# Product-key layer: TensorE works through its steps two at a time

## What was changed

TensorE goes through the steps in pairs: two `hidden`, two `build_plane`, two `outputs`. The two planes of a pair lie beside each other in the two banks of `ps_p`, which were half used, and ScalarE copies both with one instruction, after the second. ScalarE's other work in the turn is moved to fit: both Gelus after the copy, `exps` from step 3 to the pair that begins at step 2. VectorE and GpSimd have the order of before.

```diff
@@ -3298,7 +3298,7 @@
         upper = sb("upper", [P, EN])
         gap, total, inv = sb("gap", [P, PH, K8]), sb("total", [P, PH]), sb("inv", [P, PH])
         doubled = sb("doubled", [P, 3, 2, EN])
-        ps_p = ps("ps_p", [P, 2, 512])[:, :, 0:TC * J].rearrange("p h (j n) -> p h j n", j=J)
+        ps_p = ps("ps_p", [P, 2, 512]).rearrange("p h (j n) -> p h j n", j=J)
         ps_u = ps("ps_u", [P, 2, JS, P])
         ps_y = ps("ps_y", [P, 512])[:, 0:D]
         ps_sim = ps("ps_sim", [P, 2, 512])
@@ -3381,13 +3381,14 @@
             def build_plane(tile, k):
                 pe.wait_ge(s["first_ready"], tile * K + (k + 1))
 
-                after(pe, s["plane_kept"], tile * K + k)
+                if k % 2 == 0:
+                    after(pe, s["plane_kept"], tile * K + k)
                 wait(pe, s["second_ready"], tile * K + (k + 1))
                 for token in range(TC):
                     for half in range(2):
                         rows = slice(EN * half, EN * half + EN)
                         for part in range(W3):
-                            last = nc.tensor.matmul(ps_p[:, half, :, token], first[rows, k % 2, token, :],
+                            last = nc.tensor.matmul(ps_p[:, half, :, k % 2 * TC + token], first[rows, k % 2, token, :],
                                                     second_weighed[rows, k % 2, part, token, :],
                                                     start=(part == 0), stop=(part == W3 - 1))
                 last.then_inc(s["plane_ready"], 1)
@@ -3413,18 +3414,22 @@
                 last.then_inc(s["step_done"], 1)
 
             def turn(t, par, ahead, choose, build, finish):
-                for k in range(K):
+                for k in range(0, K, 2):
+                    pair = (k, k + 1)
                     if build:
                         if not finish and k == 0:
                             pe.wait_ge(units_loaded, 32)
-                        hidden(t + 1, k)
-                        build_plane(t + 1, k)
-                    if ahead and k == 3:
+                        for step in pair:
+                            hidden(t + 1, step)
+                        for step in pair:
+                            build_plane(t + 1, step)
+                    if ahead and k == 2:
                         similarities(t + 3)
                     if choose and k == 6:
                         turn_entries(t + 2)
                     if finish:
-                        outputs(t, k)
+                        for step in pair:
+                            outputs(t, step)
 
             similarities(0)
             all_turns(pe, turn)
@@ -3460,10 +3465,10 @@
                 if k == 0:
 
                     after(act, s["weighed"], tile * K + (2 - K))
-                act.wait_ge(s["plane_ready"], tile * K + (k + 1))
+                act.wait_ge(s["plane_ready"], tile * K + (k + 2))
                 nc.scalar.copy(
-                    plane[:, par].rearrange("p j (h n) -> p h j n", h=2)[:, :, :, TC * k:TC * k + TC],
-                    ps_p).then_inc(s["plane_kept"], 1)
+                    plane[:, par].rearrange("p j (h n) -> p h j n", h=2)[:, :, :, TC * k:TC * k + 2 * TC],
+                    ps_p).then_inc(s["plane_kept"], 2)
 
             def gelus(tile, k):
                 act.wait_ge(s["units_ready"], tile * K + (k + 1))
@@ -3472,19 +3477,22 @@
                 nc.scalar.activation(units[:, k], ps_u[:, k % 2], ACT.Gelu).then_inc(s["activated"], 1)
 
             def turn(t, par, ahead, choose, build, finish):
-                for k in range(K):
+                for k in range(0, K, 2):
+                    pair = (k, k + 1)
                     if build and not finish:
-                        gelus(t + 1, k)
+                        for step in pair:
+                            gelus(t + 1, step)
                     if build:
                         keep_plane(t + 1, 1 - par, k)
-                    if choose and k == 3:
+                    if choose and k == 2:
                         exps(t + 2)
-                    if ahead and k == 3:
+                    if ahead and k == 2:
                         keep_similarities(t + 3)
                     if choose and k == 6:
                         keep_entries(t + 2, par)
                     if build and finish:
-                        gelus(t + 1, k)
+                        for step in pair:
+                            gelus(t + 1, step)
 
             keep_similarities(0)
             all_turns(act, turn)
```

## The program it belongs to

```python
def _L1_ffn_ref(inputs, gamma, beta, w_q, keys, key_in, key_out):
    xn = (x - mu) * jax.lax.rsqrt(var + BN_EPS) * gamma + beta
    q = (xn @ w_q.T).reshape(b, n, 2, h, kd).transpose(2, 0, 1, 3, 4)
    sim = jnp.einsum('pbnhd,hkpd->pbnhk', q, keys)
    s, i = jax.lax.top_k(sim, k)                       # k = 8, for both halves of the key
    ...
    scores, pk = jax.lax.top_k(all_scores, k)          # 8 best of the 64 sums
    idx = jnp.take_along_axis(all_idx, pk, axis=-1)
    o = jnp.einsum('bnd,bnhkd->bnhk', inputs, key_in[idx])
    o = jax.nn.gelu(o, approximate=False) * jax.nn.softmax(scores, axis=-1)
    return jnp.einsum('bnhk,bnhkd->bnd', o, key_out[idx])
```

## Where the time went without the edit

| what | value |
|---|---|
| time, median of 3 runs | 3421.43 us (3409.99 to 3431.26) |
| the profiled execution: its own time, its span | 3403.72 us, 3401.8 us |
| TensorE busy over the span | 3199.0 us (94%) |
| first and last product that builds a plane (L3390), start | 1068.2 and 1701.2 us |
| TensorE busy between 1256 and 1340 us | 82.25 of 84 us |
| VectorE busy between 1256 and 1340 us | 72.43 of 84 us |
| copy of a plane by ScalarE, 128x512 (L3464), mean | 586 ns |
| copy of the similarities by ScalarE, 128x1024 (L3442), mean | 1012 ns |
| VectorE waiting in `add_outputs` for TensorE (L3605), all tiles | 36.8 us in 16 waits |
| TensorE idle once, 1092.06 to 1095.19 us (filling of the pipeline) | 3.13 us |
| granted clock 1092.0 to 1096.4, 1096.4 to 1099.7, 1099.7 to 1103.5 us | 1.00, 0.55, 0.94 |

### One profiled run, no edit

How to read it: one execution, slowest core, us unless ns; L and a number is a source line. 1 busy time by engine, 2 the same in 40 slices (tenths; PEclk the granted TensorE clock), 3 DMA queues, 4 the chain that set the end, 5 groups by cost and what they waited for, 6 DMA issues and landing times. The chain is left out here.

```text
span 3401.8 us, 105540 instructions
## 1 busy us (share of the span) xinstructions
PE 3199.0 (94%) x39150; PEld 2570.3 (76%) x39150; DVE 2267.0 (67%) x7505; ACT 1459.4 (43%) x4212; POOL 1000.4 (29%) x1620
## 2 busy tenths in 40 slices
PE   7979899999987999999989999889999999998899
PEld 6758787887765888888878778776666778877676
DVE  3767326777766988888747777774334577777655
ACT  2325335666532333333236666552111555555432
POOL 0112113333342544444423333343110111111341
PEclk9989899999997999999999999989999999999799
DMA  6643332222113000000011111016111111110333
GB/s 219 219 174 156 118 113 60 64 63 59 64 33 127 3 2 2 2 2 2 2 31 50 45 45 56 2 50 212 46 46 64 38 40 43 40 39 2 100 103 113
DMA packets 145872, 225.26 MB, mean 66 GB/s; under 512 B 14216, under 2 KB 121480, under 8 KB 143816
## 3 DMA queue, kind: packets, MB, share of 16 engines
q1 hardware_dynamic: 138816, 203.16, 18.7%
q0 software_dynamic: 6816, 18.69, 1.5%
HBM read 201.03 MB, written 38.74 MB: 70 GB/s over the span
## 5 line engine op out<-in xcount | busy, mean ns | idle before, releaser
L3348 POOL TENSOR_TENSOR l1fu_second_weighed<-l1fu_second,l1fu_parts 128x256 bf16<-128x256 bf16 x384 | 273.0, 739 | 342.1 <-DVE l1fu_second L3591 335.1
L3400 PEld LDWEIGHTS l1fu_ps_u<-l1f_xnT_all,l1f_key_in 128*128 128x128 f32 x2048 | 251.9, 195 | 16.8 <-issue 10.6
L3400 PE MATMUL l1fu_ps_u<-l1f_xnT_all,l1f_key_in 128*128 (+1 forms) x2048 | 254.8, 278 | 8.1 <-ACT l1fu_units L3472 4.6
L3411 PE MATMUL l1fu_ps_y<-l1f_key_out,l1fu_units 128*128 128x256 f32 x1024 | 250.6, 389 | 1.6 <-DVE l1fu_units L3599 1.6
L3411 PEld LDWEIGHTS l1fu_ps_y<-l1f_key_out,l1fu_units 128*128 128x128 f32 x1024 | 185.7, 190 | 33.2 <-issue 6.2
L3464 ACT COPY l1fu_plane<-l1fu_ps_p 128x512 f32<-128x512 f32 x128 | 75.0, 586 | 249.1 <-PE l1fu_ps_p L3390 249.1
L3586 DVE TENSOR_TENSOR l1fu_first<-l1fu_index,l1fu_counted 128x1024 bf16<-128x1024 bf16 x128 | 165.1, 1290 | 19.8 <-PE l1fu_ps_p L3390 17.1
L3472 ACT ACTIVATE l1fu_units<-l1fu_ps_u 128x512 f32<-128x512 f32 x128 | 76.6, 598 | 150.5 <-PE l1fu_ps_y L3411 138.5
L1056 ACT ACTIVATE l2x_scores<-l2x_scores,l2x_minus_big 128x257 f32<-128x257 f32 x256 | 129.1, 516 | 14.2 <-DVE l2x_minus_big L1142 12.4
L1056 ACT ACTIVATE l1x_scores<-l1x_scores,l1x_minus_big 128x257 f32<-128x257 f32 x256 | 129.0, 516 | 12.0 <-DVE l1x_minus_big L1142 10.4
L1056 ACT ACTIVATE l3x_scores<-l3x_scores,l3x_minus_big 128x257 f32<-128x257 f32 x256 | 128.6, 505 | 11.0 <-DVE l3x_minus_big L1142 9.6
(11 more groups left out here) (752 smaller groups left out, 8463.8 us busy)
## 6 DMA issues: line engine op xcount, KB each, us to landing
rows_by_expert<-in_zeros_dram SPq DMA_DIRECT2D x1, 17544.0 KB
l0x_ctxT<-in_ctx_T_dram SPq DMA_DIRECT2D x32, 514.0 KB, 5.2
l0x_ctx_rows<-in_ctx_dram SPq DMA_DIRECT2D x64, 256.0 KB, 3.5
l0f_w<-in_L_ffn_w_dram SPq DMA_DIRECT2D x16, 1024.0 KB, 5.2
l1x_ctx_sb<-in_ctx_T_dram SPq DMA_DIRECT2D x60, 256.0 KB, 3.7
l2x_ctx_sb<-in_ctx_T_dram SPq DMA_DIRECT2D x60, 256.0 KB, 3.3
l3x_ctx_sb<-in_ctx_T_dram SPq DMA_DIRECT2D x60, 256.0 KB, 2.8
l1x_mask_raw<-in_mask_int_dram SPq DMA_DIRECT2D x16, 514.0 KB, 4.2
```

The costliest lines, as they stand in the source:

```text
L3348: last = nc.gpsimd.tensor_tensor(second_weighed[:, k % 2, part], second[:, k % 2], parts[:, 1 - par, part, TC * k:TC * k + TC].unsqueeze(2 ...
L3400: last = nc.tensor.matmul(ps_u[:, k % 2, j, :], key_in[:, c, JS * k + j, :], xnT_all[:, c, bass.ts(tile, P)], start=(c == 0), stop=(c == C ...
L3411: last = nc.tensor.matmul(ps_y, units[:, k, j, :], key_out[:, JS * k + j, :], start=(k + j == 0), stop=(k == K - 1 and j == JS - 1))
```

## On the chip

The kernel now needs 0.74% more time.

The changed kernel takes 3439.39 us (median of 6 runs, 3437.22 to 3442.33) against 3415.4 us for the kernel before in the same number of runs: 1.0074 times as long, 95% interval 1.0056 to 1.0093. It is slower by 24 us, and the rows put this in the product-key layer, which takes 24.8 us longer. (The two profiled executions differ by 35 us; the other 10 us lie ahead of the layer and behind it, where nothing was changed.)

The account below looks back on a forecast made before the run. TensorE was taken to bound the stage: a 2.2 us stall less 0.8 us gained, net 1.4 to 2 us a turn, about 14 turns, 3421 + 25 = 3446 us. Range: 3416 to 3472 us, 8 times in 10.

Parts of the forecast that it names:

- TensorE sets the pace and VectorE has little to spare: In the product-key layer TensorE runs nearly without gap, VectorE waiting for it each turn's end; only TensorE's gains and waits count.
- The stall before plane 1: At each turn's start TensorE idles 2.2 us before plane 1: 10.5 us of chain from plane 7 against 8.3 us.
- The reason given for the stall: Plane 1 of the next tile comes right behind plane 0, ahead of outputs, while VectorE still makes its one-hot rows.
- What the pairs give: TensorE's switches between kinds of product: half as many, saving 0.2 us a pair, 0.8 us a turn.
- The clock: Should each stall also drop TensorE's clock, some 1.4 us a turn is added: 3466 us.
- The strongest way to a faster kernel: VectorE, waiting at turn's end, keeps its lead; plane 1 doesn't stall, only switches count: 3410 us; no chance given.

## Review

### Why the prediction was right, and where it was not

The prediction was slower by 25 us, 3446 us, and the kernel became slower by 24 us, 3439.39 us. The main cause of the outcome is the place of the entries (the chosen experts of a tile, which VectorE needs for its one-hot rows). In a turn TensorE goes through the eight steps of one tile, and plane 7 is the plane of the last step. With the pairs, TensorE transposes the entries behind plane 7, where it did so behind plane 6 before. VectorE stands still until they come (54.5 us in all instead of 14.7 us), and is then late for the planes at the start of the next turn. TensorE waits there before plane 1, 13 times 1.57 to 2.25 us. With the transposes and their copy alone put ahead of the last pair, the changed kernel took 3399.6 us instead of 3439.39 and was faster than the kernel before (0.996 times, 0.9942 to 0.9977). With the entries alone put behind plane 7 in the kernel before, which has no pairs, that took 3453.95 us instead of 3415.87.

- **TensorE sets the pace and VectorE has little to spare:** right. VectorE's wait for the last output of a turn, 1.16 or 1.17 us in 13 of 16 turns, was used up: in the changed kernel it is gone from all turns but the last two.
- **The stall before plane 1, forecast at 2.2 us from 10.5 us of chain against 8.3 us of TensorE's work:** right in size, where the chain runs from plane 7 over the copy, the entries, VectorE's rows and addition, and GpSimd. Measured: 10.63 us, 8.39 us, 2.24 us (in other turns 1.57 to 1.85 us). The prediction took its start from the right place behind the change, plane 7, but read the plane ahead of the transposes in the trace before as plane 7, and it was plane 6. The lengths that it took from that place hold, so the sum wasn't hurt.
- **The reason given for the stall, that plane 1 comes right behind plane 0:** this step failed. With one group of outputs put between the two planes, the stall only moved on to plane 3 (1.86 us), the mean turn stayed at 41.89 us and the kernel took 3432.91 us. The pairs don't bring plane 1 nearer to plane 7 either: TensorE took 8.23 us from plane 7's end to plane 1 before (1383.94 to 1392.17) and 8.39 us after, the transposes included. The cause was the later place of the entries, which the wrong step number hid: before, plane 1 came 13.04 us after the transposes (1379.13 to 1392.17), as a whole step of 4.5 us stood between them and plane 7's end, and GpSimd was done at 1390.47.
- **What the pairs give, forecast at 0.8 us a turn from two switches between kinds of product, each made half as often:** too small. A pair takes 8.73 us (3.56 outputs, 3.66 hidden, 1.51 planes) and two steps took 9.04 us (2 x 4.52): 0.31 us a pair, 1.2 us a turn, as each of three switches saves 0.1 us. Beside that, a wait of 1.44 to 1.77 us, which TensorE had at the start of every second turn before (the loop's body holds two turns), is 0.27 to 0.40 us with pairs. This was not foreseen, and why it shrank wasn't tried.
- **The clock, forecast as dropping behind all stalls or behind none:** neither. Six groups of outputs and two planes ahead of them were slowed, at a cost of 11.1 us together; behind a stall of 2.24 us the next outputs could run at full speed (3.72 us), and behind one of 1.71 us they took 5.41 us. With the entries put ahead of the last pair only one of the six is left, at the layer's first outputs.
- **The filling of the pipeline (from the layer's first transposes to its first outputs):** left out of the sum, and 6 us longer than before (48.0 against 42.0 us). With the entries ahead of the last pair it takes 44.5 us, so a part of it hangs on them; the rest stays open.

So the stall was sized well, but that the total came so close is in part luck: a gain that was too small made up for the missing 11 us of clock and 6 us of filling. A turn grew by 1.15 us in the mean (41.89 against 40.74), less than the 1.4 to 2 us forecast. By the rows, idle time (23.2), lower clock (11.1) and filling (6.0) add 40.3 us, and a rest of 15.5 us, found by subtraction, goes off: 24.8 us. That rest is near what the pairs give (1.2 us a turn, some 17 us in 14 turns).

The strongest way to a faster kernel, that VectorE would keep its lead, did not come about with the change as it was made, but it did with the entries ahead of the last pair: 13.4 us less than the kernel before in the layer's rows, and 16 us by the medians (3399.6 against 3415.87). In that kernel the entries come earlier than in the kernel before too, and no run put them there without pairs, so how much of the 16 us is the pairs' alone is not shown.

### What to carry to other kernels

When steps are merged into pairs, work that hung on a single step can move to the end of a pair: look for a transfer to another engine among it (here three small transposes, 0.4 us of work) and follow what that engine has to do with it before it is wanted. When an engine's wait at the end of a turn vanishes from the trace and a wait for something else appears in its place, the turn is now set by that chain; here, moving the first user only moved the stall. Put the producer earlier first, and count the gain of the merge afterwards.

### What the runs showed of the hardware

The clock of TensorE fell at some stalls and not at others of the same length: of 13 waits of 1.57 to 2.25 us before plane 1, four were followed by slowed outputs (4.57 to 5.41 us instead of 3.72), and the shortest of these four waits was 1.70 us. The granted clock in one such stretch was 0.67 of 2.4 GHz in the mean, part of it at the lower level of 1.2 GHz, though TensorE was idle for 1.71 us only, and busy for 8 us ahead of that but for 0.27 us.

In the changed kernel VectorE's one-hot rows (128x1024) take 1.21 to 1.23 us in all 93 cases in which no GpSimd instruction of the layer runs beside them, and 1.63 or 1.64 us in 31 of the 35 in which one does. GpSimd is held up as well: its two instructions that scale and shift a later tile (128x256, f32) take 0.61 us each at 1042.62 and 1043.38, where VectorE makes no one-hot rows yet, and 1.06 and 1.41 us at 1407.14 and 1408.35, beside VectorE's multiplication of hidden units by the plane and the one-hot rows of step 2. This agrees with the Trainium skill, "SBUF — State Buffer", section "SBUF: two separate sides", by which a VectorE instruction with two SBUF inputs and a GpSimd instruction that reads SBUF exclude each other at a port that they share. By the same section of the Trainium skill the later one waits for the whole of the other's instruction. One place in the trace comes near to that: one-hot rows began at 1076.98 and took 1.25 us, GpSimd's scaling began at 1077.10, took 1.60 us instead of 0.61 and ended 0.47 us behind them. GpSimd's spans are rough, so the full wait is not shown beyond that.
